# A new order of the attention units, with sums of squares in two parts and a rotation in two halves

## The diff under test

- TensorE's order in a unit becomes scores, turning of the weights of the unit before, projection, norms of the projection before, values, row work, attend. The row's mean goes to the end of the unit.
- The sums of squares are split: ScalarE copies them to a rounded part (`square_high`, float32r), GpSimd subtracts it for the rest (`square_low`), and TensorE multiplies both parts in float32r in place of one float32 matmul.
- VectorE does the rotation's products of bank 1 (`rotation_second`) ahead of the sums, and those of bank 0 (`rotation_first`) after the scaling; ScalarE's squares go the other way, bank 0 first.
- ScalarE's and GpSimd's orders change with it. `hh` goes away: the gated values are written over `gg`.

```diff
             def norms(i):
-                need(pe, p["sqadd"], i + 1)
+                need(pe, p["sq_lo_pool"], i + 1)
                 need(pe, p["scale_dve"], i)
-                pe.matmul(bank[2][:, :], blocks_s[:, :], sqs[:, i % 2, :], start=True, stop=True).then_inc(p["n2_mm"], 1)
+                pe.matmul(bank[2][:, :], blocks_r[:, :], sq_hi[:, i % 2 * T:i % 2 * T + T], start=True, stop=False)
+                pe.matmul(bank[2][:, :], blocks_r[:, :], sq_lo[:, i % 2 * T:i % 2 * T + T], start=False, stop=True) \
+                    .then_inc(p["n2_mm"], 1)
...
                 if 0 <= un < NU:
                     scores(un)
+                if 0 <= un - 1 < NU:
+                    turn(un - 1)
                 if 0 <= i < 2 * NG:
                     project(i)
+                if 0 <= i - 1 < 2 * NG:
+                    norms(i - 1)
                 if 0 <= pi + 1 < NG:
                     values(pi + 1, un % 2, min(max(n - (u < 6), 0), ROWS))
-                if 0 <= un - 1 < NU:
-                    turn(un - 1)
                 row_work(n, u)
                 if 0 <= un - 1 < NU:
                     attend(un - 1)
-                if 0 <= i < 2 * NG:
-                    norms(i)
+                if u == 2 and 0 <= n - 1 < ROWS:
+                    mean(n - 1)
...
+            def square_second(i):
+
+                need(act, p["rot_second"], i + 1)
                 act.activation(sqb[:, i % 2, 1, :], bank[1][:, :], ACT.Square).then_inc(p["sq_act"], 1)
+
+            def square_high(i):
+                need(act, p["sqadd"], i + 1)
+                need(act, p["n2_mm"], i - 1)
+                act.activation(sq_hi[:, i % 2 * T:i % 2 * T + T], sqs[:, i % 2, :], ACT.Copy).then_inc(p["sq_hi_act"], 1)
...
+                row_work(n, u)
+                if 0 <= un - 1 < NU:
+                    turned_out(un - 1)
+                if 0 <= i < 2 * NG:
+                    square_first(i)
+                if 0 <= un < NU:
+                    exponent(un)
                 if 0 <= i - 1 < 2 * NG:
                     rnorm(i - 1)
-                row_work(n, u)
                 if 0 <= i < 2 * NG:
-                    squares(i)
-                if 0 <= un < NU:
-                    exponent(un)
-                if 0 <= un - 1 < NU:
-                    turned_out(un - 1)
-                    heads_out(un - 1)
+                    square_second(i)
                 if 0 <= pi + 1 < NG:
                     values_out(pi + 1, un % 2)
+                if 0 <= un - 1 < NU:
+                    heads_out(un - 1)
+                if 0 <= i < 2 * NG:
+                    square_high(i)
...
+            def rotation_second(i):
+
+                need(dve, p["kq_mm"], 2 * i + 2)
                 need(dve, p["rotadd"], i)
...
+                turned_by(i, 1, 1, 1)
+                turned_by(i, 2, 1, 0).then_inc(p["rot_second"], 1)
+
+            def rotation_first(i):
+                need(dve, p["sq_first"], i + 1)
+                turned_by(i, 0, 0, 0)
+                turned_by(i, 3, 0, 1).then_inc(p["rot_dve"], 1)
...
                 if 0 <= un < NU:
                     maximum(un)
+                if 0 <= i < 2 * NG:
+                    rotation_second(i)
+                if 0 <= un < NU:
+                    sums(un)
                 if 0 <= i - 1 < 2 * NG:
                     scale(i - 1)
-                if 0 <= un < NU:
-                    sums(un)
                 if 0 <= i < 2 * NG:
-                    rotation(i)
+                    rotation_first(i)
                 row_work(n, u)
...
             def square_sum(i):
                 need(pool, p["sq_act"], i + 1)
+                need(pool, p["sq_lo_pool"], i - 1)
+                pool.tensor_tensor(sqs[:, i % 2, :], sqb[:, i % 2, 0, :], sqb[:, i % 2, 1, :], ALU.add).then_inc(p["sqadd"], 1)
+
+            def square_low(i):
+                need(pool, p["sq_hi_act"], i + 1)
                 need(pool, p["n2_mm"], i - 1)
...
+                at_ = slice(i % 2 * T, i % 2 * T + T)
+                pool.tensor_tensor(sq_lo[:, at_], sqs[:, i % 2, :], sq_hi[:, at_].bitcast(F32), ALU.subtract) \
+                    .then_inc(p["sq_lo_pool"], 1)
...
-                if 0 <= i < 2 * NG:
-                    square_sum(i)
                 if 0 <= un < NU:
                     normalise(un)
                 if 0 <= i < 2 * NG:
+                    square_sum(i)
+                    square_low(i)
                     rotate(i)
```

More of the change, by code:

```diff
@@ L115, in program @@
         mean_s = sbuf("mean_s", 128)
+        blocks_r = sbuf("blocks_r", 128, F32R)
+        sq_hi = sbuf("sq_hi", 2 * T, F32R)
+        sq_lo = sbuf("sq_lo", 2 * T, F32R)
         identb = sbuf("identb", 128, BF16)
@@ L123, in program @@
         xraw = sbuf("xraw", T)
-        ARENA = 38300
+        ARENA = 36136
         arena = sbuf("arena", ARENA)
@@ L177, in program @@
         gg = take(3 * T).rearrange("p (j t) -> p j t", j=3)
-        hh = take(3 * T).rearrange("p (j t) -> p j t", j=3)
         at[0] = phase_at
@@ L234, in program @@
         ew2_s = take(E * H2).rearrange("p (e f) -> p e f", e=E)
+        ht = take(2 * 2 * T).rearrange("p (s h t) -> p s h t", s=2, h=2)
         assert at[0] <= phase_at
@@ L239, in program @@
         otok = take(NTOK).rearrange("p (m c) -> p m c", c=C)
-        ht = take(2 * 2 * T).rearrange("p (s h t) -> p s h t", s=2, h=2)
         sel = wq_hi[:, 0:DK * 128].rearrange("p (i h r) -> p i h r", i=DK, h=NH)
@@ L256, in program @@
         p = group("kq_mm n2_mm v_mm s_mm t_mm pv_mm y_mm fmean_mm fvar_mm fg_mm fa_mm fy_mm "
-                  "sq_act log_act rn_act v_out exp_act pt_out o_out xs_hi_act fsq_act fln_act frs_act gelu_act "
-                  "max_dve sub_dve sum_dve rec_dve rot_dve scale_dve resid_dve fxc_dve fmul_dve xh_dve hh_dve fres_dve "
-                  "split_hi split sqadd rotadd norm_pool xs_lo_pool")
+                  "sq_first sq_act log_act rn_act v_out exp_act pt_out o_out xs_hi_act fsq_act fln_act frs_act gelu_act "
+                  "max_dve sub_dve sum_dve rec_dve rot_second rot_dve scale_dve resid_dve fxc_dve fmul_dve xh_dve hh_dve fres_dve "
+                  "split_hi split sqadd sq_hi_act sq_lo_pool rotadd norm_pool xs_lo_pool")
         wqkv_in, wo_in, w1_in, w2_in, lp_in = sem("wqkv_in"), sem("wo_in"), sem("w1_in"), sem("w2_in"), sem("lp_in")
@@ L368, in _ @@
                     place(i - 1)
+                if u == 1 and 0 <= n - 1 < ROWS:
+                    shift_row(n - 1)
                 if un % 2 and 0 <= pi + 1 < NG:
                     shift_values(pi + 1)
-                if u == 1 and 0 <= n - 1 < ROWS:
-                    shift_row(n - 1)
                 load_weights(n, u)
@@ L489, in project @@
                                (xs_hi[n % 2][:, WIN:], xs_lo[n % 2][:, WIN:]), True)
-                mm.then_inc(p["kq_mm"], 1)
+                    mm.then_inc(p["kq_mm"], 1)
             def norms(i):
-                need(pe, p["sqadd"], i + 1)
+                need(pe, p["sq_lo_pool"], i + 1)
                 need(pe, p["scale_dve"], i)
-                pe.matmul(bank[2][:, :], blocks_s[:, :], sqs[:, i % 2, :], start=True, stop=True).then_inc(p["n2_mm"], 1)
+                pe.matmul(bank[2][:, :], blocks_r[:, :], sq_hi[:, i % 2 * T:i % 2 * T + T], start=True, stop=False)
+                pe.matmul(bank[2][:, :], blocks_r[:, :], sq_lo[:, i % 2 * T:i % 2 * T + T], start=False, stop=True) \
+                    .then_inc(p["n2_mm"], 1)
             def values(pi, c, gates):
@@ L602, in down @@
                 for j, (f0, fn) in enumerate(FT):
-                    mm = pe.matmul(bank[7][:, :], w2_s[0:fn, j, :], hh[0:fn, j, :], start=(j == 0), stop=(j == 2))
+                    mm = pe.matmul(bank[7][:, :], w2_s[0:fn, j, :], gg[0:fn, j, :], start=(j == 0), stop=(j == 2))
                 mm.then_inc(p["fy_mm"], 1)
@@ L620, in row_work @@
                     project_out(m, (5, 6, 7))
-                if u == 2:
-                    mean(m)
                 if u == 3:
@@ L868, in _, with square_first @@
             act.preload_act_table_set("natural_log_exp_and_others")
-            def squares(i):
-                need(act, p["kq_mm"], i + 1)
+            def square_first(i):
+                need(act, p["kq_mm"], 2 * i + 1)
                 need(act, p["sqadd"], i - 1)
-                act.activation(sqb[:, i % 2, 0, :], bank[0][:, :], ACT.Square)
+                act.activation(sqb[:, i % 2, 0, :], bank[0][:, :], ACT.Square).then_inc(p["sq_first"], 1)
+            def square_second(i):
+                need(act, p["rot_second"], i + 1)
                 act.activation(sqb[:, i % 2, 1, :], bank[1][:, :], ACT.Square).then_inc(p["sq_act"], 1)
+            def square_high(i):
+                need(act, p["sqadd"], i + 1)
+                need(act, p["n2_mm"], i - 1)
+                act.activation(sq_hi[:, i % 2 * T:i % 2 * T + T], sqs[:, i % 2, :], ACT.Copy).then_inc(p["sq_hi_act"], 1)
             def rnorm(i):
```

(48 more changed lines are left out.)

## The computation

```python
def l2norm(t):
    return t / jnp.maximum(jnp.linalg.norm(t, axis=-1, keepdims=True), 1e-12)
...
def attn_layer(x, Wqkv, qs, ksc, Wo):
    qkv = x @ Wqkv
    q, k, v = jnp.split(qkv, 3, -1)
    ...
    q = l2norm(q) * qs
    k = l2norm(k) * ksc
    ...
    q = q * cos * scale + rotate_half(q) * sin * scale
    k = k * cos * inv + rotate_half(k) * sin * inv
    out = local_attention(q, k, v)      # windows of 32, each sees itself and the one before
    return out @ Wo

def ffn_layer(x, g, bln, W1, b1, W2, b2):
    mu = x.mean(-1, keepdims=True)
    var = ((x - mu) ** 2).mean(-1, keepdims=True)
    xn = (x - mu) / jnp.sqrt(var + 1e-05) * g + bln
    hg = xn @ W1 + b1
    a, gate = jnp.split(hg, 2, -1)
    return a * jax.nn.gelu(gate, approximate=False) @ W2 + b2
for i in range(DEPTH):                  # 6
    x = attn_layer(shift_tokens(x), ...) + x
    x = ffn_layer(shift_tokens(x), ...) + x
```

## The kernel as it stood

| | |
|---|---|
| median of 3 runs | 2135.31 us (2131.95 to 2138.78) |
| the profiled execution | 2132.16 us, its span 2130.3 us |
| TensorE (PE) busy | 1901.8 us, 89% |
| VectorE (DVE) busy | 1591.1 us, 75% |
| ScalarE (ACT) busy | 1332.0 us, 63% |
| GpSimd (POOL) busy | 1240.3 us, 58% |
| chain that ended last | PE 57%, ACT 18%, DVE 10%, issue 6%, DMA 4%, POOL 3% |

### One profiled run, no edit

How to read it: one execution, slowest core, us unless ns; L and a number is a source line. 1 busy time by engine, 2 the same in 40 slices (tenths; PEclk the granted TensorE clock), 3 DMA queues, 4 the chain that set the end, 5 groups by cost and what they waited for, 6 DMA issues and landing times.

```text
span 2130.3 us, 59295 instructions
## 1 busy us (share of the span) xinstructions
PE 1901.8 (89%) x24176; PEld 1226.0 (58%) x24176; DVE 1591.1 (75%) x2353; ACT 1332.0 (63%) x2323; POOL 1240.3 (58%) x1085
## 2 busy tenths in 40 slices
PE   6176899999999999999999999989999999788997
PEld 3034656666566666666666666656666666425774
DVE  3846778777777777777877887778778777447997
ACT  4354676666666676667666766666667666555444
POOL 1755665675556766557755577556675655202764
PEclk9688999999999999999999999999999999989999
DMA  3003444434543345434453344444444443210000
GB/s 122 0 0 74 116 114 105 99 94 109 132 103 94 97 112 136 103 94 98 111 135 97 94 101 111 121 101 99 103 97 105 114 102 92 57 46 1 1 1 21
DMA packets 110937, 187.12 MB, mean 88 GB/s; under 512 B 25678, under 2 KB 43724, under 8 KB 109772
## 3 DMA queue, kind: packets, MB, share of 16 engines
q1 hardware_dynamic: 110668, 183.32, 34.2%
HBM read 21.76 MB, written 1.05 MB: 11 GB/s over the span
## 4 chain that ended last, share of the span: by engine, by line
PE 57%; ACT 18%; DVE 10%; issue 6%; DMA 4%; POOL 3%; SPq 2%; ACTq 0%; DVEq 0%; POOLq 0%
PE bank L551 9%; PE bank L562 8%; PE bank L495 6%; PE bank L522 6%; ACT arena L899 4%; DMA arena<-xres 3%; DVE arena L1204 3%; PE bank L472 3%; PE bank L470 3%; PE bank L471 3%; ACT arena L893 2%; PE bank L730 2%; PE bank L720 2%; ACT arena L874 2%; PE bank L526 2%
## 5 line engine op out<-in xcount | busy, mean ns | idle before, releaser
L1204 DVE SCALAR_TENSOR_TENSOR arena<-bank,arena 128x512 f32<-128x512 f32 x768 | 515.9, 734 | 1.8 <-ACT arena L875 1.3
L1421 POOL TENSOR_TENSOR arena<-arena 128x512 f32<-128x512 f32 x192 | 243.9, 1270 | 286.5 <-ACT arena L875 286.5
L1431 POOL TENSOR_TENSOR arena<-arena 128x512 f32<-128x512 f32 x192 | 246.9, 1286 | 281.2 <-DVE arena L1204 281.2
L905 ACT ACTIVATE arena<-bank 128x512 f32<-128x512 f32 x192 | 114.7, 597 | 346.8 <-PE bank L551 346.8
L551 PEld LDWEIGHTS bank<-arena 128*64 128x64 f32 x6144 | 196.2, 138 | 200.2 <-ACT arena L899 122.3
L1218 DVE TENSOR_REDUCE arena<-bank 128x8 f32<-128x512 f32 x192 | 132.2, 689 | 236.7 <-PE bank L526 236.7
L551 PE MATMUL bank<-arena 128*64 128x64 f32 x6144 | 222.9, 226 | 52.2 <-ACT arena L899 52.2
L522 PEld LDWEIGHTS bank<-arena 128*32 128x32 f32 x12288 | 181.1, 110 | 146.4 <-issue 144.7
L1432 POOL TENSOR_TENSOR arena<-arena 128x512 f32<-128x512 f32 x192 | 257.5, 1341 | 0.0
L1212 DVE SCALAR_TENSOR_TENSOR arena<-bank,arena 128x1024 f32<-128x1024 f32 x192 | 233.7, 1217 | 17.4 <-POOL arena L1432 10.9
L1436 POOL TENSOR_TENSOR arena<-arena 128x512 f32<-128x512 f32 x192 | 200.5, 1044 | 64.1 <-DVE arena L1228 64.1
(11 more groups left out here) (244 smaller groups left out, 3763.4 us busy)
## 6 DMA issues: line engine op xcount, KB each, us to landing
arena<-arena SPq DMA_DIRECT2D x384, 128.0 KB, 2.3
arena<-arena SPq DMA_DIRECT2D x768, 64.0 KB
arena<-arena SPq DMA_DIRECT2D x96, 384.0 KB, 3.5
arena<-in_wqkv SPq DMA_DIRECT2D x6, 1536.0 KB, 7.6
arena<-arena SPq DMA_DIRECT2D x96, 96.0 KB, 3.6
arena<-in_wo SPq DMA_DIRECT2D x6, 512.0 KB, 4.8
xraw<-xres SPq DMA_DIRECT2D x24, 128.0 KB, 3.2
arena<-xres SPq DMA_DIRECT2D x24, 128.0 KB, 3.2
```

Of the source, the lines that this page charges most:

```text
L1204: ins = dve.scalar_tensor_tensor(t4[:, o, :], bank[a][:, :], lp[:, pi // GROUPS // B, gain:gain + 1], rot_s[:, at_ + t, :], ALU.mult, ALU. ...
L1421: pool.tensor_tensor(sqs[:, i % 2, :], sqb[:, i % 2, 0, :], sqb[:, i % 2, 1, :], ALU.add).then_inc(p["sqadd"], 1)
L1431: pool.tensor_tensor(dst[:, 0, :], t4[:, 0, :], t4[:, 1, :], ALU.subtract)
```

## On the chip

The kernel now needs 7.6% more time.

The changed kernel takes 2298.91 us (median of 4 runs, 2294.69 to 2302.03) against 2135.98 us before in the runs beside it: 163 us more, a ratio of 1.0763 with a 95% interval of 1.0738 to 1.0788. The profiled execution took 2294.69 us, its span is 2292.8 us.

What follows compares the result with a forecast made beforehand. The prediction took TensorE to bound the kernel before, and a new closed loop through four engines after: +90 us from 9.2 against 8.75 us a unit, +43 us for Gelu, about +135 us, so 2272 us, between 2225 and 2325 us.

Steps and rivals of the forecast that it cites:

- The length of the round: Closed loop of waits through four engines, from one unit to the next: 8.9 us plus handovers, about 9.2 us.
- six handovers: Waits between engines in that closed loop: some 0.3 us together, added to 8.9 us of operations.
- The Gelu units: ScalarE, one unit of eight: Gelu and two table loads now precede exponent and sums; 1.8 us for 24 rows, +43 us.
- The sum: Whole kernel: +90 us and +43 us, about +135 us; slower by over 0.3% given 0.91.
- The round against the pace before: Loop of 192 units: 9.2 us a unit against 8.75 us before, +90 us.
- TensorE's shorter norm: Two one-pass matmuls replace TensorE's float32 norm matmul; pays nothing, since TensorE now waits.
- The other side of the prediction: TensorE sets the pace at 8.15 us a unit, about 2020 us; faster by over 0.3% given 0.07.

## Looking back

### Why the prediction was right

**The main cause.** The changed kernel is 163 us slower (2298.9 against 2136.0 us) because it closes a round through VectorE, GpSimd and ScalarE that takes 9.21 us from one unit to the next in its quiet units (those without Gelu and without extra work on GpSimd). Before, TensorE was busy for 94% of the loop, and a unit took 8.64 us on average over all 192 (8.75 between 300 and 1700 us). VectorE's first rotation half may not overwrite its products before GpSimd has added those of the unit before; GpSimd's adds stand behind the new low part, that behind ScalarE's new copy, the copy behind the square sum and normalise, and normalise waits for the softmax sums, which VectorE now does behind that same rotation half. With one more buffer for those products, and every operation and order kept, the kernel took 2114.9 us, 184 us less and 1.1% under the kernel before. Opening that single handover takes back the whole loss.

**The length of the round.** The prediction added it up from durations of the kernel before: about 9.2 us. One quiet unit of the changed kernel measures 9.21 us. The parts, by starts in the trace, handovers included: rotation half 1.33, sums with reciprocal and handover 0.99, normalise 1.00, square sum 1.31 to the copy, copy and handover 0.71, low part 1.24, two adds 1.26 and 1.37 to the next rotation half. The durations could be carried over because the operations of the round took as long in both kernels (square sum 1.27 and 1.28 us, normalise 1.04 in both). The prediction spoke of four engines and six handovers of 0.3 us together; the round has three engines and four handovers, and the gaps in them (0.03 to 0.10 us each) come to 0.29 us, so that term was right in size and miscounted.

**The Gelu units.** The prediction gave 1.8 us for each of 24 rows, since Gelu and two table loads now stand ahead of the exponent. In the changed kernel such a unit took 10.78 us (normalise at 1007.96 and at 1018.74), 1.57 us over a quiet one. Over the whole loop these units are 34 us above quiet ones, instead of 43.

**The sum.** Predicted +135 us, measured +163 us, inside the range. From the first start of normalise to the last, 191 units on, the loop took 1649.9 us before and 1810.3 us after, so the loop holds 160 us of it. Four terms of the sum were off, and in part they cancel:

- The round against the pace before: put at +90 us, since the pace before was read as 8.75 us from the middle of the kernel. Over all units it was 8.64, and 191 x (9.21 - 8.64) is 109 us.
- Gelu: put at 43 us, measured 34.
- The units just ahead of the Gelu units were left out. They take about 9.8 us, since the low part and the first rotation add run beside two VectorE operations there and last 1.73 and 1.48 us instead of 1.29 each. Together they add 14 us.
- The units in which GpSimd also splits the next block's weights or the next row's tokens into a rounded part and the rest were left out too. In one of them normalise came 9.38 us after the last, in the next 10.60. Together they add 10 us. The last units of the loop, which have no projection, take 8 us off.

**TensorE's shorter norm pays nothing.** It was said that TensorE would wait, and it does: from 94% busy in the loop it falls to 84% (300 to 1100 us). The other side of the prediction, a kernel that TensorE paces at about 2020 us, needed the round to be absent. It is there in this kernel, and no run reached 2020 us. With the split of the sums of squares undone and all orders kept, TensorE was 97% busy and the kernel took 2057.2 us: the rest of the change gains 3.7% over before, and the split in it costs 242 us. Of those, 184 us come back by the second buffer alone. The remaining 58 us come with the split even so; whether they are its work on GpSimd, that on ScalarE or a longer round stays open.

**Place, not amount.** An unused GpSimd add of 128x512 put inside the round cost 158 us over the kernel; behind the rotation adds, outside the round, it cost 18 us. So the added work of the low part is not what costs by its amount. By the Trainium skill, "GPSIMD Engine Reference", section "4.1 Engine selection", two-input elementwise work is about twice as slow on GpSimd as on VectorE and so belongs on VectorE. The durations agree here (1.27 us for the 128x512 square sum on GpSimd, 0.68 us for a 128x512 two-input multiplication on VectorE), but the 140 us between those two places show that GpSimd's time for an add mattered mainly inside the round.

**What I got wrong on the way.** Taking only the sums ahead of the rotation half brought 2222.2 us, not the 2060 to 2150 I expected. It opened the round, but by the trace another takes its place, though no run tested it: the sums wait for ScalarE's exponent (265 us in 1400, against 26.5 in the changed kernel), and the exponent stands behind the copy of the unit before in ScalarE's order. After an edit to an order, all rounds have to be counted anew, not only the one that it opens. For the add inside the round I took 1.25 us and 192 units; it took 0.98 us in a quiet unit, and the Gelu units absorbed it (10.77 us with it and without).

### What to carry to other kernels

When work is moved within in-order engines, follow each buffer with a single copy round the engines back to its writer, add the durations and the handovers (0.03 to 0.10 us each here), and compare that round with the present pace, taken over the whole loop; a round that exceeds it sets the new pace, however idle every engine in it looks. If the round is closed by a buffer that is overwritten, a second buffer opens it without giving up the order. To tell a round from a load, put the same unused operation once inside and once outside.

### What the runs showed of the hardware that was not expected

TensorE's clock fell behind a wait for normalise, in a unit in which GpSimd had a weight split as well. Stretches of the changed kernel around one such wait; the columns are the stretch, its length in us, the busy time of PE, PEld, DVE, ACT and POOL, then the granted clock, the DMA share and GB/s:

```profile
1055.40:1058.20 2.80, 0.12 (x9) 0.10 (x1) 2.77 (x6) 1.04 (x3) 2.80 (x4) 1.00 0.08 19
1058.20:1059.40 1.20, 1.16 (x7) 1.07 (x8) 1.17 (x3) 0.00 (x0) 1.20 (x1) 1.00 0.39 92
1059.40:1061.00 1.60, 1.51 (x4) 0.65 (x2) 0.61 (x1) 1.53 (x3) 0.86 (x2) 0.51 0.44 103
1061.00:1063.00 2.00, 1.51 (x5) 1.32 (x6) 0.00 (x0) 1.96 (x5) 2.00 (x3) 0.50 0.42 98
1063.00:1065.00 2.00, 2.00 (x7) 1.12 (x6) 0.99 (x2) 1.13 (x2) 1.92 (x3) 0.50 0.00 0
...
1059.86 0.63 PE L473 MATMUL bank<-xs_hi,wq_lo 128*128 128x512 f32 x1
```

TensorE did almost nothing for 2.8 us, worked for 1.2 us at the full 2.4 GHz, and then ran at 1.2 GHz (a granted clock of 0.50) for over 5 us; a projection matmul (the last line) took 0.63 us there instead of 0.39. From 300 to 1500 us the granted clock was 0.96 to 0.97, where it was 0.99 to 1.00 before. The Trainium skill, "TensorE: Matmul & The Clock Gate", section "What's actually happening", says that the gate follows how busy the array has been lately; the trace agrees, the fall coming behind the idle stretch. The round of a quiet unit has no step on TensorE, so the clock doesn't lengthen it; what the clock cost in other units, no run shows.

GpSimd's float32 add of 128x512 took 1275 ns with two different sources and 1065 ns with the same tensor given twice. Normalise, with one source broadcast, took 1043 ns. The Trainium skill, "GPSIMD Engine Reference", section "2.1 Instruction dispatch", states that both inputs share one read port; that these two forms are quicker here is a measurement, and no run of this case tells the reason.

VectorE and GpSimd were both slower in one place where they ran side by side. In the unit ahead of the Gelu unit VectorE multiplies and scales the feed-forward layer's tokens (L1269, L1272) while GpSimd computes the low part and the first rotation add. Timeline of the changed kernel:

```profile
1001.06 0.68 DVE L1269 TENSOR_TENSOR arena<-arena 128x512 f32<-128x512 f32 x1
1001.15 1.73 POOL L1454 TENSOR_TENSOR sq_lo<-arena,sq_hi 128x512 fp32r<-128x512 f32 x1 [0.74 <-ACT sq_hi L889]
1001.78 1.38 DVE L1272 TENSOR_SCALAR arena<-arena 128x512 f32<-128x512 f32 x1
...
1002.84 1.48 POOL L1465 TENSOR_TENSOR arena<-arena 128x512 f32<-128x512 f32 x1
...
1994.20 0.55 DVE L1272 TENSOR_SCALAR arena<-arena 128x512 f32<-128x512 f32 x1
```

L1272 took 1.38 to 1.60 us in the 22 rows in which GpSimd ran beside it, and 0.55 us in the two in which GpSimd was idle, as at 1994.20. GpSimd's two operations take 1.29 us each elsewhere (median). L1269 kept its 0.68 us in 23 of 24 rows. The kernel before shows the same (1.74 us for its second rotation add there). No run took this overlap away.
